# Attention scores of four batches as three products of upper and lower parts

**Profiler page.** How to read it: one execution, slowest core, us unless ns; L and a number is a source line. 1 busy time by engine, 2 the same in 40 slices (tenths; PEclk the granted TensorE clock), 3 DMA queues, 4 the chain that set the end, 5 groups by cost and what they waited for, 6 DMA issues and landing times.

```text
span 1732.3 us, 33454 instructions
## 1 busy us (share of the span) xinstructions
PE 1606.0 (93%) x11440; PEld 1417.4 (82%) x11440; DVE 1113.4 (64%) x2774; ACT 965.0 (56%) x1689; POOL 1023.0 (59%) x926
## 2 busy tenths in 40 slices
PE   5999998999999899899989997989988789999997
PEld 4777776977799799888977987888988779989897
DVE  4555753546587689766766887656755545766766
ACT  3555553346676576336745744547644446666665
POOL 0000573048667405727877607778888788888882
PEclk9999998999999999999999999999999989999999
DMA  3533434555713302467463206981359973443351
GB/s 111 215 128 129 149 108 170 146 161 171 203 60 103 123 2 69 126 170 154 110 212 117 71 4 179 257 237 51 83 119 251 245 165 77 66 87 77 53 107 25
DMA packets 239842, 220.48 MB, mean 127 GB/s; under 512 B 20928, under 2 KB 207680, under 8 KB 239680
## 3 DMA queue, kind: packets, MB, share of 16 engines
q1 hardware_dynamic: 114720, 116.84, 22.4%
q0 software_dynamic: 58112, 63.75, 17.7%
q10 hardware_dynamic: 66848, 37.76, 7.2%
HBM read 102.38 MB, written 115.88 MB: 126 GB/s over the span
## 4 chain that ended last, share of the span: by engine, by line
PE 67%; DVE 13%; DMA 8%; POOL 5%; issue 4%; ACT 3%; SPq 0%; ACTq 0%; DVEq 0%; POOLq 0%
PE psum L1682 6%; PE psum L1671 6%; PE psum L1775 6%; PE psum L1853 6%; POOL yk L661 5%; PE psum L1843 5%; DMA xe<-rows_in 5%; PE psum L1879 4%; PE psum L1832 4%; PE psum L1864 4%; PE psum L1872 4%; PE psum L1834 4%; PE psum L1833 4%; PE psum L1799 3%; PE psum L1733 3%
## 5 line engine op out<-in xcount | busy, mean ns | idle before, releaser
L661 POOL DMA_INDIRECT yk<-rows_out,slots x384 | 549.9, 1432 | 235.6 <-DMA rows_out<-ye 116.0
L626 POOL DMA_INDIRECT rows_in<-sc,slots x384 | 400.0, 1042 | 118.9 <-issue 90.1
L999 ACT ACTIVATE qT<-psum 128x512 f32<-128x512 f32 x256 | 139.1, 595 | 136.5 <-PE psum L1843 136.3
L1487 DVE TENSOR_TENSOR v<-psum,causal 128x512 f32<-128x512 f32 x128 | 87.8, 690 | 158.5 <-PE psum L1853 158.2
L900 ACT COPY xT<-psum 128x512 f32<-128x512 f32 x256 | 145.1, 594 | 75.7 <-PE psum L1834 68.6
L1832 PE MATMUL psum<-w_hi,x_hi 128*128 128x512 f32 x384 | 169.9, 442 | 10.2 <-DVE x_lo L1463 9.5
L621 POOL COPY sc<-wk 128x4 f32<-128x4 f32 x96 | 28.1, 293 | 241.7 <-DVE wk L1210 119.1
L1775 PE MATMUL psum<-gu,xeT 128*128 x928 | 160.5, 318 | 0.0
L859 ACT COPY xeT<-psum 128x512 f32<-128x512 f32 x116 | 68.0, 586 | 162.0 <-PE psum L1764 161.0
L1834 PE MATMUL psum<-w_hi,x_lo 128*128 128x512 f32 x384 | 153.4, 399 | 0.0
L1833 PE MATMUL psum<-w_lo,x_hi 128*128 128x512 f32 x384 | 152.7, 398 | 0.0
(11 more groups left out here) (192 smaller groups left out, 3358.3 us busy)
## 6 DMA issues: line engine op xcount, KB each, us to landing
xe<-rows_in SPq DMA_DIRECT2D x116, 264.0 KB
rows_out<-ye ACTq DMA_DIRECT2D x116, 256.0 KB
rows_in<-gu SPq DMA_DIRECT2D x44, 480.0 KB
sc<-d_xn POOLq DMA_DIRECT2D x32, 256.0 KB, 3.8
d_xn<-xn SPq DMA_DIRECT2D x13, 512.0 KB, 3.5
rows_in<-sc,slots POOLq DMA_INDIRECT x384
yk<-rows_out,slots POOLq DMA_INDIRECT x384, 3.6
rows_in<-gu SPq DMA_DIRECT2D x11, 432.0 KB, 6.2
```

Source lines behind the costliest of these rows:

```text
L626: nc.gpsimd.indirect_dma_start(rows_in[layer][part_h], bass.IndirectOffsetOnAxis(ap=slots[layer][b][:, j:j + 1], axis=0), sc[at][:, t, :], ...
L661: nc.gpsimd.indirect_dma_start(back_place(layer, b)[:, t, :], None, rows_out[layer][part_of(b)], bass.IndirectOffsetOnAxis(ap=slots[layer] ...
```

**Timings so far.**

- median of 3 runs (lowest to highest): 1738.94 us (1730.71 to 1741.49)
- profiled execution, its own time: 1734.16 us
- its span in the profile: 1732.3 us
- mean granted clock of TensorE: 0.974
- busy: PE, DVE, ACT, POOL: 93%, 64%, 56%, 59%
- chain that ended last: PE, DVE, DMA, POOL: 67%, 13%, 8%, 5%
- stretch 120 to 162 us (attention): PE, DVE, ACT busy: 42.00, 23.30, 22.93 us
- stretch 204 to 246 us (attention): PE, DVE, ACT, POOL busy: 42.00, 27.07, 25.86, 33.91 us

**Computes.**

```python
xn = _layernorm(x, axis=-1)
# _L0_attn_ref, W_Q, W_K, W_V of 128 x 128
Q = jnp.einsum('bnd,de->bne', X, W_Q)
K = jnp.einsum('bnd,de->bne', X, W_K)
V = jnp.einsum('bnd,de->bne', X, W_V)
A = jnp.einsum('bne,bme->bnm', Q, K) * scale
A = jax.nn.softmax(A, axis=-1)
s = jnp.einsum('bnm,bme->bne', A, V)
# then, per layer: x = x + s * silu(ffn(xn))
# layer 0: 8 experts, top 2; layer 1: retention with 8 heads in place of attention,
# 32 experts, top 4, and a shared expert
```

**Change tried.** For batches 0 to 3 ScalarE copies the transposed input twice, once rounded to float32r (s_hi, in the first two thirds of w1_hi) and once in full (xT); VectorE subtracts (s_lo, in w1_lo). The query is copied rounded (q_hi, in the last third), and VectorE subtracts it from the bank (q_lo). The scores are q_hi x_hi + q_hi x_lo + q_lo x_hi. Batches 4 to 7 keep the full product. For all batches the second projection of the query moves from tile 4 to tile 6, and the two of the values from tiles 5 and 6 to tiles 4 and 5. Waits follow.

```diff
--- before.py
+++ after.py
@@ -178,6 +178,11 @@
         xeT, sg, hm, hT = [sb(name, [P, 2, GRP * P]) for name in ("xeT", "sg", "hm", "hT")]
         ye = sb("ye", [P, YE, GRP * D])
         rS = [flat(sg), flat(hm)]
+
+
+        SPLIT = 4
+        s_hi, s_lo = [[w[:, i, :] for i in range(2)] for w in (w1_hi, w1_lo)]
+        q_hi, q_lo = w1_hi[:, 2, :], w1_lo[:, 2, :]
         xT1 = [flat(hT), flat(ye)[:, 0:T]]
 
 
@@ -303,6 +308,8 @@
         r_slot = [signal(f"r_slot{i}") for i in range(2)]
         a_q = signal("a_q")
         a_qs = signal("a_qs")
+        a_ql = signal("a_ql")
+        a_xl = signal("a_xl")
         a_v = signal("a_v")
         a_vs = signal("a_vs")
         a_s = signal("a_s")
@@ -794,11 +801,15 @@
 
             def transposed_sb(b, h):
                 act.wait_ge(xT_ps[0], 2 * b + h + 1)
-                nc.scalar.copy(xT[b % 2][:, h * BANK:(h + 1) * BANK], prep_bank(b, h)).then_inc(xT_sb, 1)
+                half = slice(h * BANK, (h + 1) * BANK)
+                if b < SPLIT:
+                    nc.scalar.copy(s_hi[b % 2][:, half], prep_bank(b, h))
+                nc.scalar.copy(xT[b % 2][:, half], prep_bank(b, h)).then_inc(xT_sb, 1)
 
             def query_sb(b, h):
                 act.wait_ge(a_q, 2 * b + h + 1)
-                nc.scalar.copy(qT[b % 2][:, h * BANK:(h + 1) * BANK], prep_bank(b, 2 + h)).then_inc(a_qs, 1)
+                dst = q_hi if b < SPLIT else qT[b % 2]
+                nc.scalar.copy(dst[:, h * BANK:(h + 1) * BANK], prep_bank(b, 2 + h)).then_inc(a_qs, 1)
 
             def attention(batches):
                 def soft(g):
@@ -824,8 +835,8 @@
                         if b + 1 < B:
                             if q < 2:
                                 transposed_sb(b + 1, q)
-                            if q in (3, 4):
-                                query_sb(b + 1, q - 3)
+                            if q in (3, 6):
+                                query_sb(b + 1, q // 6)
                             if q == 6:
                                 router_exp(0, b + 1)
                         if (b, q) == (0, 0):
@@ -1328,6 +1339,16 @@
                 dve.wait_ge(g_done, 2 * b + p + 1)
                 yield
 
+            def input_lo(b, h):
+                half = slice(h * BANK, (h + 1) * BANK)
+                dve.wait_ge(xT_sb, 2 * b + h + 1)
+                tt(s_lo[b % 2][:, half], xT[b % 2][:, half], s_hi[b % 2][:, half], ALU.subtract).then_inc(a_xl, 1)
+
+            def query_lo(b, h):
+                half = slice(h * BANK, (h + 1) * BANK)
+                dve.wait_ge(a_qs, 2 * b + h + 1)
+                tt(q_lo[:, half], prep_bank(b, 2 + h), q_hi[:, half], ALU.subtract).then_inc(a_ql, 1)
+
             def value_sb(b, h):
                 dve.wait_ge(a_v, 2 * b + h + 1)
                 nc.vector.tensor_copy(v0[b % 2][:, h * HALF:(h + 1) * HALF, :].rearrange("p t d -> p (t d)"),
@@ -1371,12 +1392,9 @@
                         if n < B:
                             ln_root(n)
                     if q in (4, 5):
-                        if q == 5 and nx < B:
-                            value_sb(nx, 0)
                         if n < B:
                             norm0(n, q - 4)
                     if q == 6 and nx < B:
-                        value_sb(nx, 1)
                         router_choose(0, nx)
                     if q == 7 and nx < B:
                         router_index(0, nx)
@@ -1399,7 +1417,13 @@
                 largest(start)
                 for b in batches:
                     for q in range(NT):
-                        g = b * NT + q
+                        g, nx = b * NT + q, b + 1
+                        if q in (2, 3) and nx < SPLIT:
+                            input_lo(nx, q - 2)
+                        if q in (4, 7) and nx < SPLIT:
+                            query_lo(nx, q // 7)
+                        if q in (5, 6) and nx < B:
+                            value_sb(nx, q - 5)
                         if g - 2 >= start:
                             attended(g - 2)
                         if q + 1 < NT or b != batches[-1]:
@@ -1588,6 +1612,10 @@
             ln_root(0)
             norm0(0, 0)
             norm0(0, 1)
+            input_lo(0, 0)
+            input_lo(0, 1)
+            query_lo(0, 0)
+            query_lo(0, 1)
             router_logits(0, 0)
             value_sb(0, 0)
             value_sb(0, 1)
@@ -1661,14 +1689,33 @@
                 ins.then_inc(r_row[layer], 1)
 
             def attention(batches):
+                def taken_out(b, halves):
+
+                    pe.wait_ge(a_qs, 2 * b + halves)
+                    if b < SPLIT:
+                        pe.wait_ge(a_ql, 2 * b + halves)
+
                 def scores(g):
                     b, q = g // NT, g % NT
                     if q == 0:
-                        pe.wait_ge(a_qs, 2 * b + 2)
+                        if b < SPLIT:
+                            pe.wait_ge(a_xl, 2 * b + 2)
+                        taken_out(b, 1 if b else 2)
+                    if q == HALF:
+                        taken_out(b, 2)
                     if g >= 2:
                         pe.wait_ge(a_p, g - 1)
-                    for h in range(2):
-                        ins = mm(bank[(g % 2) * 2 + h], columns(qT[b % 2], q), columns(xT[b % 2], h, BANK), start=True, stop=True)
+                    scores_ps = [bank[(g % 2) * 2 + h] for h in range(2)]
+                    if b < SPLIT:
+                        x_hi, x_lo = s_hi[b % 2], s_lo[b % 2]
+                        for h in range(2):
+                            mm(scores_ps[h], columns(q_hi, q), columns(x_hi, h, BANK), start=True, stop=False)
+                            mm(scores_ps[h], columns(q_hi, q), columns(x_lo, h, BANK), start=False, stop=False)
+                        for h in range(2):
+                            ins = mm(scores_ps[h], columns(q_lo, q), columns(x_hi, h, BANK), start=False, stop=True)
+                    else:
+                        for h in range(2):
+                            ins = mm(scores_ps[h], columns(qT[b % 2], q), columns(xT[b % 2], h, BANK), start=True, stop=True)
                     ins.then_inc(a_s, 1)
 
                 def attend(g):
@@ -1687,7 +1734,7 @@
                     n = b + 1
                     if q == 0 and n < B:
                         if b:
-                            pe.wait_ge(a_vs, 2 * n)
+                            taken_out(b, 2)
                         if b == PER:
                             pe.wait_ge(r_tab[0], 1)
                         pe.wait_ge(ln_xn[0], NT * n + HALF)
@@ -1706,16 +1753,16 @@
                         pe.wait_ge(r_got[0], n)
                         project_q(n, 0)
                     if q == 4 and n < B:
-                        pe.wait_ge(a_qs, 2 * n + 1)
-                        project_q(n, 1)
+                        taken_out(n, 1)
+                        project_v(n, 0)
                     if q == 5 and n < B:
-                        pe.wait_ge(a_qs, 2 * n + 2)
-                        project_v(n, 0)
-                    if q == 6 and n < B:
                         pe.wait_ge(a_vs, 2 * n + 1)
                         project_v(n, 1)
+                    if q == 6 and n < B:
+                        pe.wait_ge(a_vs, 2 * n + 2)
+                        project_q(n, 1)
                     if q == 7 and b == PER - 1:
-                        pe.wait_ge(a_vs, 2 * n + 2)
+                        taken_out(n, 2)
                         expert_row(0, 0)
 
                 start = batches[0] * NT
@@ -2012,6 +2059,7 @@
                 if through:
                     pe.wait_ge(a_od, NT * through)
                     pe.wait_ge(a_vs, 2 * min(B, through + 1))
+                    pe.wait_ge(a_qs, 2 * min(B, through + 1))
                     pe.wait_ge(r_got[0], through)
                 if groups_before[at]:
                     pe.wait_ge(m_y, groups_before[at])
```

**Outcome.** Run time went down by 0.65%.

The kernel takes 1727.28 us (median of 13 runs, 1716.66 to 1732.98) against 1737.18 us of before in the same comparison (13 runs, 1728.39 to 1745.50). The ratio is 0.9935, 95% interval 0.9913 to 0.9958: about 11 us less, 7 to 15 by the interval. The profiled execution has a span of 1719.4 us at a mean granted clock of 0.977.

What follows compares the result with a forecast made beforehand. TensorE was taken to bound attention over batches 0 to 3. Terms of -8.0 (scores), -0.5 (first tiles) and +0.8 us (start) sum to -7.7, from 1738.9 to 1731; predicted 1732 us, range 1723 to 1742.

Steps and rivals of the forecast that it cites:

- TensorE bounds the stage: Attention, batches 0 to 3: TensorE works without a gap, so the time the scores take there sets the end.
- The saving per tile: Scores on TensorE: six reduced products occupy 1.47 us against 1.72, saving 0.25 us a tile, 8.0 us over 32 tiles.
- Slack hides the side work: ScalarE and VectorE, per batch: two 0.59 us copies and four subtractions of about 0.7 us fit 2.4 us of slack.
- 0.5 us more from the first tiles at half clock: First tiles of attention: with the clock still half, the faster scores save perhaps 0.5 us more.
- The start delayed by 0.75 us: Start of the kernel: two more copies, less 0.43 us of ScalarE idle, put the first scores off by about 0.75 us.
- What attention gains reaches the end: Behind attention: layer 0's mixture and GpSimd's scatter move with it, so nearly all of the 7.7 us reaches the end.
- The way to the other side: Scores: six products not overlapping between banks cost 2.4 us against 1.72; kernel ends at 1761 us; slower by over 1%: 0.06.

**Why the prediction was right on the mechanism and small on one term.**

The main cause: in the attention over batches 0 to 3 TensorE sets the pace, and a tile's scores, as six products of float32r parts (reduced products below) in place of two full float32 products, cost it 0.33 us less. The trace gives 38.96 us for a batch with the change and 41.61 without, and attention over batches 0 to 5 ends 9.65 us earlier. The measured change, ratio 0.9935 with an interval of 0.9913 to 0.9958, is 7 to 15 us. With all upper and lower parts made but the full products used, the ratio was 1.0004 (0.9976 to 1.0033) and a batch took 41.60 us, so the gain comes from the products themselves and not from the copies, the subtractions or the new order of the projections. With the new order alone the ratio was 0.9994 (0.9971 to 1.0017).

The time alone would have confirmed little. The forecast of 1732 us came with a range of 1723 to 1742, which would also have held no change at all (1737). The measured 1727.28 us lies 4.7 us under the forecast. Of these, 1.8 us are the median of before, 1738.94 us then and 1737.18 in the comparison; 0.8 us are the rounding up of 1731.2 to 1732; the rest, 2.1 us, is about what the saving per tile was short of, though whole runs can't place it, as their interval is 7 to 15 us. What confirms the mechanism is the trace.

Point by point:

- **TensorE bounds the stage: right.** With the term of the query's lower part left out, two products less per tile, a batch went from 38.96 to 35.25 us, 0.46 us a tile. From batch 1 on, what is taken off TensorE appears whole; in batch 0 one tile then waited 0.82 us for its exponential.
- **The saving per tile, forecast at 0.25 us: this term was mis-sized; it measured 0.33.** It had been read as 1.72 us for the full products, from start to start, less 1.47 us between the start of the first reduced product and the start of what follows six of them. But the first of six is recorded 0.08 us ahead of its turn: 0.31 us to the next, where all others are 0.23 apart. These 0.08 us belong to the product with the values in front of it, and the prediction counted them as a cost of the six. Six products at 0.231 us are 1.39 us, and over 32 tiles the difference is 2.6 us. With half of each tile's scores full and half in parts, a batch took 40.28 us, midway between 41.61 and 38.96, as a price per product wants it. The Trainium skill, "FP8 and Floating Point Precision", section "TensorE Precision Notes", says that a true FP32 product makes four passes through the array. The trace agrees roughly: a full product occupies 0.86 us, 3.7 times the 0.231 us of a reduced one. With each reduced product taken as one such pass, six passes in place of eight would save a quarter of 1.72 us, an estimate of 0.43 us from that page's four passes. The measured 0.33 us decides.
- **Slack hides the side work: right but for one tile.** In batch 2 the exponential of a tile is done 2.1 us ahead of its transposes even with the extra copies and subtractions. With all side work and no faster product a batch took 41.60 us, as before, and attention ended only 0.7 us later. In batch 0 one tile had no slack left: its exponential ended 0.1 us ahead of the transposes, the router's products behind them started 0.06 us after the full copy of the next input had ended, and the tile gained 0.19 us in place of 0.33.
- **0.5 us more from the first tiles at half clock: mis-sized, about 0.1.** Only one tile's scores ran at a low granted clock (0.53 to 0.54 from 35 to 40 us, after TensorE had stood idle for about 5 us), and its tile shortened by 0.46 us, 0.13 more than the others. The scores of the two tiles ahead of it ran at full pace (reduced products 0.23 us apart from 27.26 us on) and were followed by that idle time, so that a saving in them reached nothing. What one tile gained here and another lost to the side work cancel: batch 0 shortened by 2.65 us (42.07 to 39.42, from its first transposes to those of batch 1), like the others. In two traces with full products for all scores that same first tile took 4.74 and 5.43 us, so a term of 0.1 us lies within what executions differ by.
- **The start delayed by 0.75 us: too much.** The second full copy of the input ended 0.42 us later, although the input itself came 0.07 us earlier, so the copies cost 0.49 us. They overlap, which the sum left out: each is 0.59 us long, but they start 0.48 apart. The first transposes of exponentials began 0.28 us later (35.31 against 35.03 us). That figure is not the copies' alone, since with no side work at all they once began at 34.25 us.
- **What attention gains reaches the end: right within what can be measured.** The mixture's first product moved by 10.3 us, against 9.65 at attention's end; the 0.7 us between are a wait for a transfer that varied from 5.16 to 6.28 us in four traces. The spans differ by 12.9 us, but the stages behind attention took anywhere from 1446 to 1460.5 us in six executions, the two longest at the lowest mean granted clocks (0.970 and 0.971); how the few us beyond 9.65 divide between the change and that spread stays open.
- **The way to the other side**, reduced products that do not overlap when they alternate between banks, did not come: they start 0.23 us apart.

The prediction's terms gave 7.7 us. Only 30 of the 32 tiles have their scores behind the first transposes of exponentials; 30 x 0.33 us less the 0.28 us by which those transposes began later make 9.6 us, and attention ended 9.65 us earlier. All of these are read from the same two traces, so this is an account that closes and no second test.

**What to carry to other kernels.**

Price a pipelined instruction by the step between starts in the middle of a group, never by the stretch from the first one's start: the first start can be booked early, and a small error is multiplied by every tile. Where TensorE is without gaps, as here, three reduced products in place of one full float32 product saved 0.86 - 3 x 0.231 = 0.17 us per 512 columns at full clock, as long as the copies and subtractions for the parts fit the slack of the others; run the side work with the old products to see that it does, and look for the tile with the least slack, since faster products take slack away as well. To place a gain under 1% read the period of the changed stage in the trace, since whole runs of one kernel spread by 16 to 17 us here.

**What the runs showed of the hardware.**

- Reduced products into two banks in turn start 0.23 us apart for 512 columns, with a weight load for each, in the order of this change (two with the same weights, then the other bank) as in the retention's projections.
- Behind a full product of 512 columns the first reduced one is recorded 0.63 us ahead of the second (140.78 to 141.41 us), behind the product with values 0.31 us, where the later ones are 0.23 apart; in both cases the sum over the whole group fits (0.86 + 3 x 0.231 = 1.55 us, and 1.79 + 6 x 0.231 = 3.18 us against 3.17 measured).
- Among 13 runs of the changed kernel those at a mean granted clock of 0.970 to 0.971 took 1727.3 to 1733.0 us and those at 0.977 to 0.978 took 1717.4 to 1721.2 us. With the new order alone one run at 0.978 took 1742.0 us all the same. So the clock goes with the spread between runs in the main; no run here set it, so it isn't shown to be the cause.
